# Layer-norm statistics one block earlier on VectorE in the feed-forward stage

### Which function is being tuned?

```python
def _quant_act(x):
    scale = jnp.maximum(jnp.max(jnp.abs(x), axis=-1, keepdims=True), EPS) / 127.0
    return jnp.clip(jnp.round(x / scale), -128.0, 127.0) * scale

def bitlinear(x, w):
    return jnp.einsum('bsi,oi->bso', _quant_act(x), _quant_weight(w))

gate = jax.nn.sigmoid(bitlinear(x, w_gate))
h = gate * bitlinear(x, w_up)
ffn = bitlinear(h, w_down)

x = _layernorm(x + attn(x))
x = _layernorm(x + xattn(x, ctx, itok))
x = _layernorm(x + ffn(x))
```

### Which lines change?

VectorE's slot takes the statistics (bn_stats, bn_aggr) of block n-3 instead of block n-4, behind the reciprocal of block n, and behind its own addition into X for the last three blocks. Its program so has one slot less. No operation is added or removed, and the other engines' programs are unchanged.

```diff
-                if has(3) and n - 3 >= LATE:
+                if has(3):
                     e = n - 3
-                    x = X[:, e, :]
-                    wait(dve, s_dn, e + 1)
-                    wait(dve, s_dsc, e + 1)
-                    wait(dve, s_y, e)
-                    nc.vector.scalar_tensor_tensor(x, dP[e % 2][:, 0:C], dsc[:, e:e + 1], x, ALU.mult, ALU.add).then_inc(s_y, 1)
-                if has(4):
-                    e = n - 4
+                    if e >= LATE:
+                        x = X[:, e, :]
+                        wait(dve, s_dn, e + 1)
+                        wait(dve, s_dsc, e + 1)
+                        wait(dve, s_y, e)
+                        nc.vector.scalar_tensor_tensor(x, dP[e % 2][:, 0:C], dsc[:, e:e + 1], x, ALU.mult, ALU.add).then_inc(s_y, 1)
                     wait(dve, s_y, e + 1)
                     nc.vector.bn_stats(stats[:, e, :], X[:, e, :]).then_inc(s_stats, 1)
                     wait(dve, s_stats, e + 1)
                     nc.vector.bn_aggr(moments[:, e, :], stats[:, e, :]).then_inc(s_mom, 1)
 
-            blocks(slot, 4)
+            blocks(slot, 3)
```

### Where does the old version spend its time?

How to read it: one execution, slowest core, us unless ns; L and a number is a source line. 1 busy time by engine, 2 the same in 40 slices (tenths; PEclk the granted TensorE clock), 3 DMA queues, 4 the chain that set the end, 5 groups by cost and what they waited for, 6 DMA issues and landing times. The chain is left out here.

```text
span 1521.5 us, 54043 instructions
## 1 busy us (share of the span) xinstructions
PE 1392.2 (91%) x19830; PEld 1042.1 (68%) x20034; DVE 1188.1 (78%) x2764; ACT 1261.2 (83%) x4047; POOL 1249.0 (82%) x1292
## 2 busy tenths in 40 slices
PE   5998999999999999999999999768999999975997
PEld 3666777777777777777777777536777777763554
DVE  4777787777777777777777778678888889964997
ACT  4876888888888888888888887379999999994797
POOL 4899889889889898898898898358888889862787
PEclk9999999999999999999999999599999999996999
DMA  7600000000000000000000000043443433331012
GB/s 236 168 30 16 3 17 17 3 16 17 3 17 16 3 16 17 3 17 17 3 16 17 3 3 3 5 163 87 114 111 107 113 100 95 98 77 28 1 43 70
DMA packets 58372, 71.69 MB, mean 47 GB/s; under 512 B 14560, under 2 KB 42528, under 8 KB 58112
## 3 DMA queue, kind: packets, MB, share of 16 engines
q1 hardware_dynamic: 58112, 68.22, 15.5%
HBM read 29.39 MB, written 4.19 MB: 22 GB/s over the span
## 5 line engine op out<-in xcount | busy, mean ns | idle before, releaser
L442 DVE SCALAR_TENSOR_TENSOR X<-projP,r,X 128x256 f32<-128x256 f32 x512 | 211.2, 475 | 3.7 <-PE projP L259 3.6
L239 PEld LDWEIGHTS svP<-W,xT 128*128 128x128 bf16 x3072 | 182.3, 98 | 30.2 <-DVE scores L429 0.2
L505 POOL TENSOR_TENSOR y_sql<-y_sq 128x512 bf16<-128x512 f32 x128 | 133.0, 1039 | 79.8 <-ACT y_sq L326 79.4
L239 PE MATMUL svP<-W,xT 128*128 128x128 bf16 x3072 | 192.4, 219 | 0.0
L210 PE MATMUL qkssP<-xT,W 128*128 128x512 bf16 x641 | 161.8, 383 | 33.3 <-issue 20.3
L210 PE MATMUL kP<-xT,W 128*128 128x512 bf16 x768 | 187.6, 380 | 0.0
L259 PE MATMUL projP<-W,y 128*128 128x256 bf16 x1024 | 178.9, 277 | 3.3 <-POOL yl L505 3.2
L341 ACT ACTIVATE probs<-scores,ntop 128x64 f32<-128x64 f32 x512 | 170.5, 339 | 2.1 <-DVE ntop L432 2.1
L1082 ACT ACTIVATE x_probs<-xsP,x_ntop 128x64 f32<-128x64 f32 x512 | 152.2, 326 | 18.4 <-DVE x_ntop L1156 17.6
L796 POOL TENSOR_TENSOR qhl<-qh 128x1024 bf16<-128x1024 f32 x64 | 121.2, 1893 | 41.6 <-issue 35.7
L505 POOL TENSOR_TENSOR k_sql<-k_sq 128x512 bf16<-128x512 f32 x128 | 133.1, 1040 | 22.7 <-ACT k_sq L346 22.1
(11 more groups left out here) (254 smaller groups left out, 4911.7 us busy)
## 6 DMA issues: line engine op xcount, KB each, us to landing
x_turned<-x_turn SPq DMA_DIRECT2D x128, 128.0 KB, 2.1
oB<-oA SPq DMA_DIRECT2D x256, 64.0 KB, 2.0
w_stage<-in_wqkvp SPq DMA_DIRECT2D x16, 512.0 KB, 3.3
x_stage<-in_xT SPq DMA_DIRECT2D x8, 512.0 KB, 4.1
X<-in_x SPq DMA_DIRECT2D x1, 4096.0 KB, 16.7
x_stage<-in_ctxT SPq DMA_DIRECT2D x8, 512.0 KB, 4.5
out<-X SPq DMA_DIRECT2D x7, 512.0 KB, 2.9
okv<-in_L_xattn_W_o SPq DMA_DIRECT2D x1, 2048.0 KB, 12.0
```

The source lines that it names most:

```text
L239: last = nc.tensor.matmul(svP[:, b * D:(b + 1) * D], xT[:, u, c, t * TILE + b * P:t * TILE + (b + 1) * P], weight(parity, z, 2, c), start= ...
L442: last = nc.vector.scalar_tensor_tensor(acc, projP[:, b * C:(b + 1) * C], r[:, PB + b:PB + b + 1], acc, ALU.mult, ALU.add)
L505: return nc.gpsimd.tensor_tensor(dst[:, :], src[:, :], high(src, slice(None), 0, TILE), ALU.subtract)
```

### How fast was the old version?

| | before |
|---|---|
| time, median of 3 (lowest to highest) | 1523.45 us (1523.39 to 1525.03) |
| time of the profiled execution | 1523.39 us |
| its span | 1521.5 us |
| busy over the span: PE, DVE, ACT, POOL | 91%, 78%, 83%, 82% |
| feed-forward stage | about 1404 us to the end |
| in 1400 to 1480: mean of hs on DVE (L1425), of its maximum (L1428) | 1284 ns, 1220 ns |
| in 1400 to 1480: mean of hm on POOL (L1395), of the X addition (L1389), of the power over four columns (L1377) | 1118 ns, 727 ns, 1046 ns |

### What was expected?

The prediction took GpSimd's chain of waits to bound the feed-forward stage, with VectorE nearly as full. Its terms, 7.1 + 1.4 + 0.3 - 1.2 = 7.6 us slower, gave 1531.0 us, range 1528.0 to 1533.0.

### Did it help?

Run time went up by 0.63%.

| | before | after |
|---|---|---|
| median | 1522.45 us (1519.72 to 1525.03, 6 runs) | 1530.43 us (1528.49 to 1533.86, 6 runs) |
| ratio | | 1.0063, 95% interval 1.0042 to 1.0085 |
| profiled execution, its span | 1523.39 us, 1521.5 us | 1533.69 us, 1531.8 us |

The change costs 8.0 us by the medians, 10.3 us between the two profiled spans. The runs of each kernel spread over some 5 us. Of the 40 recorded runs of the changed kernel, the first six behind the profiled one make the median; of all 40 one took 1789.79 us at a granted clock of 0.745 and one 1550.43 us at 0.929, and the other 38 took 1528.24 to 1534.51 us at 0.971 to 0.983.

What follows compares the result with a forecast made beforehand.

Steps and rivals of the forecast that it cites:

- the rival: Feed-forward stage: other waits already hold VectorE back as long, only the tail's gain is left, 1522.3 us; chance of same 0.05.
- The step on four blocks' time: Feed-forward rounds of four blocks: 14.5 us instead of 13.1, 1.4 us lost each time, 7.1 us over five whole rounds.
- The beginning: VectorE-bound beginning of the feed-forward stage: statistics starting one block earlier cost about 0.3 us.
- The last blocks: Feed-forward blocks after the five whole rounds, up to block 31: another 1.4 us lost.
- The gain at the end: Kernel's tail: power over three columns, its add and one pair of statistics leave the end, an estimated 1.2 us gained.

### Why was the prediction right, and where two of its terms missed?

The change moved VectorE's layer-norm statistics from block n-4 to block n-3 in slot n of the feed-forward part; the kernel went from 1522.45 to 1530.43 us, ratio 1.0063 (1.0042 to 1.0085). The forecast was 1531.0 us in a range of 1528.0 to 1533.0.

**The main cause.** Statistics of block n-3 need GpSimd's addition into X of slot n, which GpSimd makes just before it takes up block n's h. VectorE, an engine that works in order, can then never be ahead of that point. Every fourth block GpSimd also spends 1.97 us on roots (before the change hm follows hm after 4.75 us across the roots, and after 2.78 us otherwise). Before the change VectorE worked on through them and GpSimd caught up in the three blocks between; GpSimd's own work, 13.09 us per four blocks, set the pace, with VectorE's 12.8 us hidden behind it. After the change VectorE stands idle 1.58 us in every root slot and then can't deliver its reciprocals in time, so GpSimd waits in the other three: 14.48 us per four blocks, 6.99 us over the five rounds from block 8 to 28. The prediction named this mechanism, and the rival, that other waits would already hold VectorE back as long, falls with it. The Trainium skill's page "Trainium Architecture — The Big Picture", section "Inside one NeuronCore", says that engines run in parallel, each from its own instruction stream, and meet only through semaphores; this trace agrees, and shows the other side: one wait 1.58 us long holds up everything behind it in that stream, here h, the maximum and the reciprocal of the next block.

**Shown by taking either half away.** With the changed order and no roots on GpSimd, four blocks take 12.82 us, as with the old order and no roots, and the two kernels take 1519.8 and 1518.9 us beside 1521.05 us of the kernel before on the same chip. With the roots kept and the statistics put behind h of the next block, so that VectorE asks for X later, four blocks take 13.08 us and the kernel 1519.7 us. With the roots only put behind the addition into X, the wait moved one block on (1.17 us) and four blocks still took 14.09 us, the kernel 1526.6 us in its one run. The stretch from hm of block 0 to VectorE's addition into block 31 says the same without the spread of the stages ahead: 103.21 us before the change and 112.68 after it, 102.63 with the changed order and no roots, 103.46 with the statistics behind h, 110.27 with the roots behind the addition.

**The step on four blocks' time** was put as 14.5 us instead of 13.1, and 14.48 instead of 13.09 was measured. It was added up along VectorE from the late statistics to the next late addition, from distances read in the trace of before, and each held: from the statistics to the next reciprocal 3.14 us (3.13 was put), two blocks at 3.20 us, 0.25 us to GpSimd's hinv, and 4.66 us from there to the end of the next addition into X behind the roots (4.64). For GpSimd the Trainium skill's page "Perfetto Trace Analysis", section "GPSIMD Engine Instruction", advises to time its instructions by the spacing of their starts; here the power that reports 1.05 us is followed by the next operation 1.13 us after its start (1435.09 to 1436.22).

**The beginning** was put at +0.3 us, measured +0.35: VectorE is the limit in blocks 4 to 7 of the kernel before, and the earlier statistics add one more block of that kind.

**The last blocks were undersized.** The prediction put them at +1.4 us, the loss of one more round, which holds only if the end follows GpSimd's last hm. That hm did come 1.40 us later still (block 28 to 31: 8.33 us before, 9.73 after), but the addition into block 31 came 2.13 us later. TensorE works in order too: the products and transposes of the last blocks stood behind the up product of block 30, and that waited for VectorE's h of block 29, held up by the wait for X. So the term failed because after the change the last blocks follow VectorE's h and no longer GpSimd's hm. h of block 29 began 2.22 us ahead of hm of block 28 in the kernel before (1500.16 and 1502.38) and 0.18 us behind it in the kernel after (1510.47 and 1510.29); with the statistics behind h of the next block it began 2.22 us ahead again, and the stretch from that hm to the addition into block 31 took 12.62 us, beside 12.38 before and 14.51 after. The chain of waits of the kernel after goes this way and not by hm:

```profile
1509.19 0.69 POOL X L1389
1509.88 0.02 issue
1509.90 0.44 DVE ln_stats L1440
...
1510.47 1.30 DVE hs L1425
1511.77 0.04 issue
1511.81 1.04 PE uP L1323 x4
1512.85 0.87 PE dP L1332 x8
1513.72 0.45 PE hmP L1339 x8
1514.17 0.86 PE gP L1323 x4
1515.03 1.02 PE uP L1323 x4
```

From the end of that addition into X to the transposes of block 29 are 7.05 us; before the change they were 4.93 us, by way of hm and one block's matmuls.

**The gain at the end did not arrive.** It was put at 1.2 us, for the root of three columns leaving the end. VectorE did finish 1.07 us sooner after the last addition into X (2.67 instead of 3.74 us). From there to the end of the span, however, it took 4.33 us instead of 3.00, as the last store landed 3.9 us after its issue instead of 2.5. In the three other kernels with the changed order at the end, which finish the normalization after 2.67 us as well, this stretch was 3.64, 3.51 and 3.45 us and the last store landed 3.1 or 3.2 us after its issue; in the one without roots that keeps the old end, 3.05 us and 2.5 us. So between 0.4 and 1.3 us were given back against the 1.07 us won. That the three stores, issued within 1.4 us, hold each other up fits this but was not tested by itself, and the cause stays open.

The two misses, 0.7 us on the last blocks and 1.5 us at the end (0.3 us lost where 1.2 were to be gained), make the span's loss 10.3 us where the sum said 7.6 (0.57 us lie ahead of the stage). The medians differ by 8.0 us with an interval of 6.4 to 12.9 us (0.42% to 0.85% of 1522.45), which holds both.

**That the forecast lay only 0.6 us from the measured median is in part luck.** It started from 1523.45 us, the median of three runs of the kernel before; three further runs took 1519.72 to 1521.51 us, and 25 on another occasion had a median of 1521.05. So the start was probably 1.0 to 2.4 us too high, while the loss was put 2.1 us too low by the profiled stage (7.6 put, 9.7 measured; by the medians 0.4 us too low), and the two cancel at least in part.

### What carries over to other kernels?

- When two engines are both nearly full (here 13.09 and 12.8 us per four blocks) and one has a burst, the slack that matters is how far the other may run ahead. Asking for a result one block sooner cost 1.4 us per burst with no operation added. To cost such a change, follow the start times of both engines through one whole period, burst included.
- Moving the burst only moves the wait. Moving the consumer behind its engine's next long operation gave the lead back here (13.08 us per four blocks), as did leaving it one block later (13.09 us).
- An earlier end of computing counts only as far as the last store follows it. And the last blocks need not be paced by the engine that sets the middle: in the kernel before GpSimd set the middle, and in the changed one the end followed VectorE's h through the in-order queue of TensorE.
- When a difference is a few us of 1500, compare stretches inside the changed stage. Here the stage began at 1402.3 to 1407.1 us in six profiled executions with the same code ahead of it.

### What was not expected of the hardware?

With the statistics between h and its maximum, VectorE took 3.08 us per block instead of 3.20 where nothing held it up, with the same operations. The maximum used to start 1.32 us behind h, its input (1433.15 to 1434.47 in the kernel after); the independent statistics start 1.20 us behind h (1436.65 to 1437.85), before its reported 1.28 us are over. So a dependent neighbour cost 0.12 us more than an independent one here. The two neighbours are also different operations (a maximum and the statistics), so that the dependence alone makes the difference is not shown.
